# Token half outermost in the Q and K projections, contraction block outermost in the scores

## The edit

Three loops are turned around. In the Q and the K projection the token half `nbq` goes outside the contraction loop `dc`, and the wait for the transpositions moves inside: ahead of half 0 for the first four tiles of the group, ahead of half 1 for all eight. In the scores the contraction loop `qc` goes outside the halves, and the semaphore T is raised once for each tile, at the last matmul, and no longer once for each half. The number and the shapes of the matmuls stay the same.

```diff
@@ emit_qproj
+        half_snap = trd_snap[("q", g * 8 + 3)]
         full_snap = trd_snap[("q", g * 8 + 7)]
-        for _s in range(3):
-            p.wait("tensor", TRDs[_s], full_snap[_s])
         for qc in range(8):
             p.wait("tensor", SC, pO_free_sc[u % 2])
             p.wait("tensor", V, pO_free_v[u % 2])
-            for dc in range(DC):
-                for nbq in range(2):
+            for nbq in range(2):
+                snap = half_snap if nbq == 0 else full_snap
+                for _s in range(3):
+                    p.wait("tensor", TRDs[_s], snap[_s])
+                for dc in range(DC):
                     p.emit("tensor", lambda e, qc=qc, dc=dc, nbq=nbq, u=u: e.matmul(
@@ emit_QK
-        for h in halves:
-            for qc in range(8):
+        hl = halves[-1]
+        for qc in range(8):
+            for h in halves:
                 p.emit("tensor", lambda e, t=t, h=h, qc=qc, j=j: e.matmul(
                     sp[j][:, h * 512:h * 512 + 512],
                     Q_sb[:, qc * 2048 + t * 128: qc * 2048 + t * 128 + 128],
                     K_sb[:, qc * 1024 + h * 512: qc * 1024 + h * 512 + 512],
                     start=(qc == 0), stop=(qc == 7)),
-                    inc=(T if qc == 7 else None))
+                    inc=(T if (qc == 7 and h == hl) else None))
@@ emit_kproj
+        half_snap = trd_snap.get(("kv", kb2, 3), v_lnT_ev)
         full_snap = trd_snap.get(("kv", kb2, 7), v_lnT_ev)
-        for _s in range(3):
-            p.wait("tensor", TRDs[_s], full_snap[_s])
         rot = 0
         for kc in range(8):
             p.wait("tensor", SC, pO_free_sc[rot])
             p.wait("tensor", V, pO_free_v[rot])
-            for dc in range(DC):
-                for nbq in range(2):
+            for nbq in range(2):
+                snap = half_snap if nbq == 0 else full_snap
+                for _s in range(3):
+                    p.wait("tensor", TRDs[_s], snap[_s])
+                for dc in range(DC):
                     p.emit("tensor", lambda e, kc=kc, dc=dc, nbq=nbq, rot=rot: e.matmul(
```

## The computation

```python
def _L0_attn_ref(x, W, b):
    qkv = jnp.einsum('btc,cd->btd', x, W) + b
    q, k, v = jnp.split(qkv, 3, axis=-1)
    weights = jnp.einsum('btc,bTc->btT', q, k) * (1.0 / math.sqrt(1024))
    mask = jnp.tril(jnp.ones((T, T), dtype=jnp.float32))
    logits = jnp.where(mask == 0, -9e15, weights)
    return jnp.einsum('btT,bTc->btc', jax.nn.softmax(logits, axis=-1), v)
...
x = x + _L0_attn_ref(_layernorm(x), L0_attn_W, L0_attn_b)
x = x + _L0_ffn_ref(_layernorm(x), router_w, w1, w2, shared_gate_up, shared_down, shared_gate_w)
```

## The kernel as it stood

| what | value |
|---|---|
| median time (2 runs) | 2561.97 us (2561.94 to 2562.01) |
| profiled execution, its own time | 2562.69 us |
| its span in the profile, slowest core | 2561.2 us |
| TensorE matmuls busy | 2118.8 us, 83% |
| Q projection (line 261) busy, idle before | 59.9 us, 99.6 us |
| K projection (line 501) busy, idle before | 222.6 us, 62.1 us |
| scores (line 346) busy, idle before | 253.8 us, 56.9 us |
| probabilities times V (line 415) busy, idle before | 261.7 us, 69.2 us |

### Its profile

One profiled execution on the slowest core, in us unless ns is written; L12 is line 12 of the kernel. 1 busy time (PEld: TensorE's weight loads), 2 busy tenths in 40 slices (PEclk: granted clock), 3 DMA queues, 4 the chain that ended last, 5 costly groups with the idle time before them and its releaser, 6 DMA issues.

```text
span 2561.2 us, 26095 instructions; the slowest of 8 cores (2541.3 to 2561.2 us)
## 1 busy us (share of the span) xinstructions
PE 2118.8 (83%) x9409; PEld 928.3 (36%) x9600; DVE 729.1 (28%) x945; ACT 706.2 (28%) x1256; POOL 58.7 (2%) x190
## 2 busy tenths in 40 slices
PE   0345999889899897979771566899999999999999
PEld 0122343334333343433330222344444444444444
DVE  3422432442433515243332111303022130211203
ACT  4203333332433425353524222020211102011120
POOL 0000000000000000000000000000000000000000
PEclk9777999999999998999895788999999999999999
DMA  7453321330522404052314333003322222322023
GB/s 156 91 87 88 75 53 37 85 75 21 116 56 60 103 24 102 30 117 56 95 31 66 50 50 50 1 1 49 50 34 33 34 34 44 55 34 33 1 33 132
DMA packets 204063, 149.72 MB, mean 58 GB/s; under 512 B 176160, under 2 KB 176288, under 8 KB 203936
## 3 DMA queue, kind: packets, MB, share of 16 engines
q1 hardware_dynamic: 189872, 101.88, 16.8%
q0 software_dynamic: 14064, 46.16, 11.7%
HBM read 142.79 MB, written 8.39 MB: 59 GB/s over the span
## 4 chain that ended last, share of the span: by engine, by line
PE 69%; ACT 8%; DMA 8%; DVE 5%; issue 3%; SPq 3%; ACTq 2%; DVEq 2%
PE pO L893 17%; PE sp L872 17%; PE pO L532 9%; PE pO L501 9%; DMA xb<-xkv 4%; PE pO L415 4%; PE sp L797 3%; PE sp L792 3%; DMA xb<-xq 3%; PE sp L346 2%; SPq L226 2%; PE pO L261 2%; ACTq L51 2%; PE pO L842 2%; DVEq L51 2%
## 5 line engine op out<-in xcount | busy, mean ns | idle before, releaser
L893 PE MATMUL pO<-w_sb,hb 128*128 128x512 bf16 x2008 | 441.2, 379 | 2.1
L872 PE MATMUL sp<-Q_sb,w 128*128 128x512 bf16 x2006 | 441.0, 379 | 2.2
L902 DVE SCALAR_TENSOR_TENSOR O<-pO,c_sb,O 128x1024 f32<-128x1024 f32 x128 | 164.3, 1284 | 719.7 <-PE pO L893 719.7
L880 ACT ACTIVATE hb<-sp 128x1024 bf16<-128x1024 f32 x128 | 130.9, 1023 | 753.1 <-PE sp L872 753.1
L415 PE MATMUL pO<-V_sb,PTd 128*128 128x512 bf16 x1066 | 261.7, 398 | 69.2 <-DMA PTd<-P 64.1
L346 PE MATMUL sp<-K_sb,Q_sb 128*128 128x512 bf16 x1066 | 253.8, 390 | 56.9 <-ACT P L388 44.5
L893 PEld LDWEIGHTS pO<-w_sb,hb 128*128 128x128 bf16 x2048 | 200.4, 98 | 241.6
L872 PEld LDWEIGHTS sp<-Q_sb,w 128*128 128x128 bf16 x2048 | 200.4, 98 | 241.6
L501 PE MATMUL pO<-xlnT,wkv_sb 128*128 128x512 bf16 x1004 | 222.6, 381 | 62.1 <-DMA xlnT<-xlnb 61.1
L532 PE MATMUL pO<-wkv_sb,xlnT 128*128 128x512 bf16 x1001 | 230.2, 380 | 1.6 <-issue 0.6
L415 PEld LDWEIGHTS pO<-V_sb,PTd 128*128 128x128 bf16 x1088 | 108.5, 101 | 215.0 <-issue 103.6
(11 more groups left out here) (81 smaller groups left out, 1035.5 us busy)
## 6 DMA issues: line engine op xcount, KB each, us to landing
xb<-xkv SPq DMA_DIRECT2D x64, 512.0 KB, 5.2
xb<-xq SPq DMA_DIRECT2D x32, 512.0 KB, 4.8
w<-w1p POOLq DMA_DIRECT2D x8, 2048.0 KB, 16.7
w_sb<-w2p POOLq DMA_DIRECT2D x8, 2048.0 KB, 16.4
out<-O SPq DMA_DIRECT2D x16, 512.0 KB, 2.6
wkv_sb<-wkvh POOLq DMA_DIRECT2D x2, 2048.0 KB, 30.9
wgu<-wguh POOLq DMA_DIRECT2D x16, 256.0 KB, 5.5
wq_sb<-wqh POOLq DMA_DIRECT2D x1, 2048.0 KB, 22.5
```

What stands on the lines that cost most here:

```text
L872: p.emit("tensor", lambda e, e_i=e_i, th=th, fc=fc, dc=dc, nbq=nbq, jj=jj: e.matmul(sp[jj][:, nbq * 512:nbq * 512 + 512], w1_sb[e_i % 2][: ...
L880: p.emit("scalar", lambda e, th=th, fc=fc, jj=jj: e.activation(out=hb[th][:, fc * 1024: fc * 1024 + 1024], in_=sp[jj][:], func=AF.Silu), i ...
L893: p.emit("tensor", lambda e, th=th, tc=tc, fc=fc, nbq=nbq: e.matmul(pO[tc % 2][:, nbq * 512:nbq * 512 + 512], hb[th][:, fc * 1024 + tc * 1 ...
L902: p.emit("vector", lambda e, tl=tl, tc=tc, e_i=e_i: e.scalar_tensor_tensor(out=O[tl][:], in0=pO[tc % 2][:], scalar=c_sb[:, tl * 8 + e_i: t ...
```

## A guess before measuring

TensorE was taken to set the pace through most of the kernel, standing idle for transpositions at three starts. Saving 8 x 216 ns = 1.73 us at each gave 5.2 us of 2562.0, so 2557 us, range 2550 to 2564 us.

## Timing with the edit

Run time stayed within half a per cent, down by 0.32%.

| | before | after |
|---|---|---|
| median time, all runs | 2563.47 us (12 runs) | 2556.75 us (13 runs) |
| ratio after/before | | 0.9968, 95% interval 0.9958 to 0.9978 |
| profiled execution: span of the slowest core | 2561.2 us | 2553.5 us |
| profiled execution: mean of the eight cores' spans | 2553.1 us | 2547.9 us |

The changed kernel is 0.32% faster, 8.2 us of 2563.5 (5.6 to 10.8 us). The executions that the ratio counts average 2562.6 us before (11) and 2554.4 us after (8). The last row of the table, the mean of the eight cores in one execution of each kernel, fell by 5.2 us.

A forecast was written before the change was run, and what follows sets the result against it.

The forecast's parts named there:

- 8 matmuls saved at each of three starts: Query groups and first key block: first half of the first output runs before the second four tiles land; 5.2 us.
- three long waits: TensorE idle for transpositions ahead of two query groups and first key block: 59.34, 39.99 and 61.09 us.
- The order of the matmuls is free: Projections and scores: swapping bank order leaves the price at 216 ns a matmul; every matmul loads its weights either way.
- Each start is worth 8 warm matmuls, 1.73 us: At each of the three starts: 8 x 216 ns = 1.73 us saved, no more than these 8 matmuls.
- the sum: Whole kernel: the three starts' savings add up to 5.2 us of 2562.0, giving 2556.8 us.
- the second wait: Wait for the last transposition, after the 8 early matmuls: the clock will have fallen again there.
- the slow start: Remaining 120 matmuls after the last transposition: they pay the slow clock as before, so the saving is at warm price.
- The gains add up: Each projection's end releases the next norms, transpositions and weights, so the three savings add: 5.2 us.
- main risk: DMA between 160 and 220 us: one more transposition caught behind weights; first key block about 10 us later, 2567 us.

## Review

### Why the prediction was right

The prediction was 2557 us: 2562.0 us less 5.2 us, from 8 matmuls saved at each of three starts. The measured median is 2556.75 us. The mechanism held; that the numbers agree to within 1 us is in part luck. The median of the kernel before had risen to 2563.47 us with more executions, and the median of 2556.75 us includes executions that the ratio leaves out. The executions that the ratio counts average 2554.4 us, and the gain on the slowest core is 8.2 us with an interval of 5.6 to 10.8 us, just above the 5.2 us predicted. What agrees with 5.2 us are the stretches themselves (5.04 us) and the means over the eight cores (4.3 +- 1.2 us in a second comparison).

**The main cause.** TensorE had three long waits for DMA transpositions, ahead of the two Q projections and of the first K projection. The change lets the first half of the first output, 8 matmuls, run when four of the eight token tiles have landed, so 120 matmuls instead of 128 stand behind the last transposition. Averaged over the eight cores, the three stretches behind it shrank from 89.68 to 84.64 us, and the cores' spans in the same profiles from 2553.1 to 2547.9 us. With every loop order of the change kept but both halves waiting for all eight tiles, the gain was gone (0.9996 of the kernel before, 0.9984 to 1.0008; the three stretches 89.39 us). With only the 48 matmuls of the three first outputs reordered, the mean of the eight cores' spans gained 4.1 +- 1.1 us, as the whole change beside it did with 4.3 +- 1.2 us. With 16 matmuls moved into each wait instead of 8, it gained 10.2 +- 1.1 us, and the three stretches fell to 79.17 us.

**The order of the matmuls is free.** The prediction said so from two rows of before: scores, one bank after the other, and the product with V, alternating, take the same 3.45 us for 16. It held: turning the scores' loop alone changed the mean of the cores by 0.5 +- 0.7 us and left the ratio at 1.0006 (0.9976 to 1.0036). Nor does the new order save weight loads, though in the scores two matmuls in a row now use the same weights: the trace has 1088 weight loads for the 1088 score matmuls after, and 1088 loads before. The Trainium skill, in "TensorE: Matmul & The Clock Gate", section "A second HAM failure mode: psum-queue depth-cycling", tells of a kernel that cycled through banks and lost throughput, which it puts down to short idle times between groups of matmuls in which the clock fell. The alternation between two banks here shows no such loss: the 16 scores still take 3.46 us, at a granted clock of 1.00.

**Each start is worth 8 warm matmuls, 1.73 us.** Measured were 1.32, 1.85 and 1.87 us, 5.04 us against the 5.2 us of the sum. The first start gave the least: its stretch fell from 29.69 to 28.37 us, and to between 28.01 and 28.35 us in the three other profiles with 8 early matmuls, so 1.3 to 1.7 us. The prediction priced them warm because it expected the clock to fall again in the second wait. The stretches of the changed kernel's slowest core show that it did (window us, its length, PE busy with matmuls started, granted clock as a share of full speed, DMA share, GB/s):

```profile
106.60:110.00 3.40, 3.40 (x8) 0.52 0.21 72
126.70:129.00 2.30, 2.30 (x6) 0.50 0.26 105
129.00:154.00 25.00, 25.00 (x114) 0.97 0.13 32
197.60:201.00 3.40, 3.40 (x8) 0.50 0.15 60
215.60:218.00 2.40, 2.40 (x6) 0.50 1.01 323
218.00:243.00 25.00, 25.00 (x115) 0.98 0.09 35
```

At the second and third start the 8 early matmuls run at about 0.5, that is at the 1.2 GHz level, and take 3.5 us. They lie inside gaps of 38.38 and 61.47 us (means after), which had been 37.69 and 61.29 us without them, so their slow pace costs next to nothing. After 16.60 and 14.45 us of idle time the 120 others start at 0.50 again, as the 128 of the kernel before did:

```profile
129.00:131.50 2.50, 2.50 (x7) 0.50 0.70 239
131.50:159.00 27.50, 27.34 (x119) 0.94 0.11 27
220.60:222.50 1.90, 1.90 (x5) 0.50 0.69 125
222.50:249.00 26.50, 26.39 (x120) 0.98 0.14 56
```

So the slow start is paid as before and the saving is at the warm price. Had the clock stayed up through the second wait, the slow start would have been saved too. That is an estimate from the rows: 120 matmuls at 216 ns are 25.9 us, the last two stretches took 28.28 and 27.99 us, so about 2 us more at each. The Trainium skill, in "TensorE: Matmul & The Clock Gate", section "Wait — 56ns, not 53.3ns?", gives 426.7 ns from start to start cold and 215.7 ns warm for 512 columns; the trace agrees with 3.45 us for 16 warm (216 ns) and 3.57 us busy for 8 cold in the first key block. Less the last one's own 0.63 us, the longest of a single matmul in the trace, that is 2.94 us for 7 steps, 420 ns.

**The gains add up.** The prediction held that a projection that ends earlier releases the next norms, transpositions and weights earlier by as much. Between the three stretches the mean gaps stayed, 37.69 us became 38.38 and 61.29 became 61.47, within what they scatter: over all eight profiles on record they are 36.76 to 39.64 us and 61.19 to 62.10 us. So one pair of profiles can't show the addition to better than a microsecond or two; the means over the cores of many executions (4.1 to 4.3 us, +- 1.2) are the firmer sign. The shift that the prediction named as its main risk, a change of the DMA traffic between 160 and 220 us with one transposition more caught behind the weights and 10 us lost, did not come: the long issue there was 20.37 us in the profiled core before and 21.73 us in that after, and the gap is the same.

**What the sum left out** is the choice of the slowest of eight cores. In the first comparison the slowest core gained 8.2 us (5.6 to 10.8). In the second comparison, run beside the kernel with only the three first outputs reordered, the same change gave it 0.11% (a loss of 0.20% to a gain of 0.42%) and the mean core 4.3 +- 1.2 us. That the mean core gained just the 5.2 us reckoned in the first comparison rests on one execution of each kernel: over nine executions of the changed kernel there the mean core's span was 2546.1 +- 0.7 us, 7.0 us below the single 2553.1 us of the kernel before. No run shows a mechanism that would give the slowest core more than the mean one. So the difference between 5 and 8 us is put down to scatter between cores and executions, which is argued and not shown; why a core's opening differs from its neighbour's by up to 10 us stays open.

### What to carry to other kernels

A finer wait is worth only the work that can be put ahead of the last arrival, not the length of the wait it shortens: here 8 matmuls of 216 ns at each of three waits of 40 to 60 us, 5.04 us in all, and about twice that, 10.51 us, with 16. Count how often the wait is really met (three of ten projections here), and how much fits ahead of it before the outputs' buffers are used up. When a program's time is that of its slowest core and a gain is a few microseconds, compare the mean of all cores' spans and the stretch itself; in the experiments the interval of the slowest core's ratio left out "no change" only for the gain of 10 us.

### What was unexpected of the hardware

At the very first start of an execution the records of the granted clock and the pace of the matmuls disagree. In the changed kernel (same columns as the stretches above):

```profile
38.80:42.00 3.20, 3.20 (x8) 1.00 0.19 76
59.60:62.00 2.40, 2.40 (x6) 0.50 0.37 94
62.00:88.00 26.00, 26.00 (x114) 0.93 0.00 1
```

and in the kernel before:

```profile
59.40:61.00 1.60, 1.60 (x4) 1.00 0.69 253
61.00:88.00 27.00, 26.89 (x120) 1.00 0.00 1
```

The first rows show a clock of 1.00, yet 4 matmuls start in 1.60 us, 400 ns each, which is near the slow pace (420 ns) and far from the 216 ns of the 1.00 rows elsewhere. In the changed kernel the next start, at 59.60 us, has 0.50 recorded, and so has each later start shown. Which of the two records errs was not tested; a pace of 400 ns at full clock shows nowhere else in the rows here, so the spacing is the safer sign for the first matmuls of a kernel.

The cores of one execution also lie farther apart than this change is worth: the spans before reach from 2541.3 to 2561.2 us, although all run the same number of instructions (9600 weight loads on each) on inputs of the same shape.
